# Half of the second layer's key projection placed inside the first layer's attention, with a new order of weight loads and of the work behind it

**Profile.** The page is one execution under the profiler, slowest core; times in us unless marked ns, Lnnn a source line. Parts: engine busy times, 40 slices in busy tenths (PEclk is TensorE's granted clock), DMA queues, the critical chain, the costliest instruction groups (busy, mean ns, idle before and its releaser), DMA issues.

```text
span 263.9 us, 6896 instructions; the slowest of 8 cores (259.4 to 263.9 us)
## 1 busy us (share of the span) xinstructions
PE 230.6 (87%) x2872; PEld 175.0 (66%) x2872; DVE 199.0 (75%) x367; ACT 182.0 (69%) x368; POOL 68.3 (26%) x88
## 2 busy tenths in 40 slices
PE   5788999848869999999996899999988798778894
PEld 1456545537646568999996787978854576553582
DVE  2658735765885996599979999996969799955541
ACT  3479537886985565788968979886773899853230
POOL 1100795595820010000000000000069999000000
PEclk9799999995999999999999999999999999999999
DMA  7993679999991477299999999999997000000001
GB/s 180 279 325 127 153 155 312 166 183 394 358 363 46 144 236 211 57 299 368 322 308 349 335 324 356 315 335 354 248 233 197 1 2 2 0 4 0 0 2 31
DMA packets 10173, 53.28 MB, mean 202 GB/s; under 512 B 1640, under 2 KB 1768, under 8 KB 4638
## 3 DMA queue, kind: packets, MB, share of 16 engines
q1 hardware_dynamic: 10142, 52.84, 66.3%
HBM read 48.20 MB, written 0.20 MB: 183 GB/s over the span
## 4 chain that ended last, share of the span: by engine, by line
PE 51%; DVE 20%; DMA 11%; SPq 9%; ACT 4%; issue 3%; POOL 1%; POOLq 0%; ACTq 0%
PE psum L580 36%; DVE shared L1228 7%; DMA Kst<-KT 6%; SPq L467 5%; DMA stage<-in_wq 5%; DVE negmax L1311 5%; PE psum L828 3%; PE psum L775 3%; PE psum L705 2%; DVE KT L1228 1%; ACT shared L1050 1%; ACT shared L1060 1%; PE psum L693 1%; SPq L449 1%; PE psum L717 1%
## 5 line engine op out<-in xcount | busy, mean ns | idle before, releaser
L995 ACT ACTIVATE W<-stage 128x512 f16<-128x512 f32 x112 | 62.9, 623 | 9.1 <-DMA stage<-in_w 5.6
L1228 DVE SCALAR_TENSOR_TENSOR W<-stage,W 128x512 f16<-128x512 f32 x96 | 61.8, 702 | 7.9 <-ACT W L995 7.5
L549 POOL TENSOR_TENSOR rstd<-ve,mhalf 100x1 f32<-100x1 f32 x4 | 3.0, 747 | 145.2 <-DVE ve L1260 127.6
L1311 DVE TENSOR_REDUCE negmax<-psum 100x1 f32<-100x722 f32 x32 | 28.7, 901 | 11.2 <-PE psum L693 11.2
L580 PE MATMUL psum<-ctxH,W 128*128 128x361 f16 x192 | 33.5, 328 | 3.2 <-DVE ctxH L1480 3.1
L580 PE MATMUL psum<-xT,W 128*128 128x100 f16 x672 | 32.5, 207 | 3.3 <-issue 2.4
L580 PEld LDWEIGHTS psum<-xT,W 128*128 128x128 f16 x672 | 31.2, 97 | 4.2 <-issue 2.5
L528 POOL TENSOR_TENSOR W<-stage,W 128x512 f16<-128x512 f32 x28 | 33.3, 1190 | 2.3
L705 PE MATMUL psum<-small,shared 100*128 100x100 f32 x192 | 25.2, 270 | 9.3 <-DVE shared L1228 7.5
L580 PE MATMUL psum<-W,ctxH 128*128 128x512 f16 x144 | 32.9, 379 | 0.0
L705 PEld LDWEIGHTS psum<-small,shared 100*128 100x128 f32 x192 | 20.3, 149 | 17.5 <-issue 14.6
(11 more groups left out here) (138 smaller groups left out, 321.4 us busy)
## 6 DMA issues: line engine op xcount, KB each, us to landing
stage<-in_w SPq DMA_DIRECT2D x32, 1024.0 KB, 9.1
Kst<-KT SPq DMA_DIRECT2D x48, 90.2 KB, 6.9
W<-in_w SPq DMA_DIRECT2D x3, 1024.0 KB, 20.8
stage<-in_wq SPq DMA_DIRECT2D x2, 1024.0 KB, 11.7
stage<-in_wv SPq DMA_DIRECT2D x2, 1024.0 KB, 10.6
stage<-in_wo SPq DMA_DIRECT2D x2, 1024.0 KB, 13.0
shared<-in_ctx SPq DMA_DIRECT2D x4, 361.0 KB, 7.7
stage<-in_wk SPq DMA_DIRECT2D x4, 256.0 KB, 6.5
```

Of the source, the lines that this page charges most:

```text
L995: nc.scalar.activation(out[:, 0, :], src, copy, scale=W_SCALE)\
L1228: return v.scalar_tensor_tensor(out, src, scale, high, ALU.mult, ALU.subtract)
L1311: v.tensor_reduce(negmax[0:TQ, h:h + 1], psum[0:TQ, 2 * (h % 2):2 * (h % 2) + 2, 0:HALF_K], AX.XY, ALU.max, negate=True).then_inc(maxed[la ...
```

**Old kernel.**

| what | before |
|---|---|
| median of 3 runs | 265.59 us |
| the profiled execution, its own time | 265.76 us |
| its span, slowest core (core 3) | 263.9 us |
| spans of the eight cores | 259.4 to 263.9 us |
| granted clock, core 3 / medians of the two dies | 0.981 / 0.993 and 0.997 |
| busy share TensorE, VectorE, ScalarE, GpSimd | 87%, 75%, 69%, 26% |
| chain that ended last, by engine | PE 51%, DVE 20%, DMA 11%, SPq 9%, ACT 4% |

**Reference program.**

```python
x = x + xattn0(layernorm(x), ctx)     # 16 heads of 32, no bias
x = x + ffn0(layernorm(x))            # 8 experts of 1024, silu, top 2 by sigmoid(logit + bias),
                                      # gates normalised by their sum
x = x + xattn1(layernorm(x), ctx, ctx)  # q, k, v and output projections with bias
x = x + ffn1(x)                       # 8 experts of 128, gelu, own layernorm scale and bias per expert, top 1

def xattn(q_in, kv):                  # 512 -> 16 heads x 32
    q, k, v = q_in @ Wq.T + bq, kv @ Wk.T + bk, kv @ Wv.T + bv
    p = softmax(q @ k.T / sqrt(32))   # 100 x 722 for each head
    return (p @ v) @ Wo.T + bo
```

**Modification.** The unit of the second layer's key weights moves from place 6 of the stream to place 4, and is split by ScalarE and VectorE instead of ScalarE and GpSimd. Key parts 0 to 3 are computed inside the first attention, each in two halves in neighbouring steps (from steps 4, 6, 8 and 12), in PSUM banks 7 and 6; the first half of part 4 is done in its last step. Parts 4 to 7 follow behind, some cut in halves around the transposes and the gate. The four unsplit units are queued behind units 7, 8 and 9 of the stream, where three of them stood ahead of unit 7 and one behind it. The second twelve stack transfers of the first layer go ahead of unit 6, and the first twelve of the second layer go as one block behind unit 10. ScalarE and VectorE split the tail's twenty pieces at other points, and VectorE's norm chain comes first in the order.

```diff
--- before.py
+++ after.py
@@ -64,7 +64,7 @@
     w1, w2 = ([(name, None, half) for half in range(2)] for name in ("w1_1", "w2_1"))
     last = [("wq1", None, 0)] + w1 + [("wo1", None, 0)] + w2
     rest = [unit for unit in rest if (unit[0][:2], unit[1]) not in RAW_STEPS]
-    return first + rest[:2] + [("wk1", None, 0)] + rest[2:] + last
+    return first + [("wk1", None, 0)] + rest + last
 
 
 STREAM = weight_stream()
@@ -124,7 +124,7 @@
 PIECES = C
 PIECE = UNIT // PIECES
 WAY = {n: "plain" for n in range(NS)}
-WAY.update({n: "deep" for n in [4, 5, 6, NS - 3]})
+WAY.update({n: "deep" for n in [5, 6, NS - 3]})
 WAY.update({n: "alone" for n in [3, NS - 2, NS - 1]})
 POOLED = ("pool", "deep", "alone")
 
@@ -177,9 +177,9 @@
                 for p, (name, e) in enumerate(FFN_STEPS) if name == "w1"}
 REST_PIECES = {p: STEP_PIECES[p][PIECES * (p == EARLY_STEP) + len(GATED_PIECES.get(p, ())):] for p in range(NSTEPS - 1)}
 
-TAIL_AT = (2, 3, 2, 1, 1, 1, 2, 1, 2, 5)
-
-ATT0_AT = (0, 0, 1, 1, 2, 1, 1, 1, 1, 1, 1, 1, 1, 0, 0, 0, 0, 0)
+TAIL_AT = (2, 2, 1, 1, 1, 3, 10)
+
+ATT0_AT = (0, 2, 2, 1, 1, 1, 1, 1, 1, 1, 1, 0, 0, 0, 0, 0, 0, 0)
 assert sum(STEP_PIECES, []) == pieces_of(AFTER_TAIL, NS - 3)
 
 
@@ -343,7 +343,9 @@
         X_ATT0, X_FFN0, X_BO, X_ATT1, X_END = 1, 2, 3, 4, 5
 
 
-        FIRST_STACK, SECOND_STACK, STACKS = 12, NS - 4, 4
+        FIRST_STACK, SECOND_STACK, STACKS = 10, NS - 4, 4
+
+        RAW_AT = {7: (0,), 8: (1,), 9: (2, 3)}
 
         V1_AT = {8: [0], 10: [1], 12: [2]}
 
@@ -357,14 +359,18 @@
 
         GATES_SET, MASK_SET = 13, 5
         STEPS = NH + 3
-        NORMALISE_AT = 12
+        NORMALISE_AT = (11, 12)
+
+
+        FIRST_PART = {4: 0, 6: 1, 8: 2, 12: 3, NH + 1: 4}
+        SECOND_PART = {s + 1: u for s, u in FIRST_PART.items() if u < 4}
         HALF_OUT_AT = 15
 
         def key_bank(layer, u):
 
             if layer == 0:
                 return u if u < 4 else J_BANK + u % 2
-            return u % 3
+            return (O_BANK + 1, O_BANK + 1, O_BANK + 1, O_BANK, 0, 1, 0, 1)[u]
 
         FIRST_KEYS = (0, 2, 1, 3)
 
@@ -462,7 +468,7 @@
                 if i % 12 == 0:
                     sp.wait_ge(k_lo[layer], 4 * pair + 4)
                     if layer == 1:
-                        sp.wait_ge(scores[0], NH)
+                        sp.wait_ge(scores[0], 8 * pair + 8)
                 at = 8 * pair + 2 * j
                 sp.dma_start(Kst[32 * r:32 * r + 32, at:at + 2, :].rearrange("p h n -> p (h n)"),
                              KT[32 * j:32 * j + 32, r % 2, 2 * pair:2 * pair + 2, :].rearrange("p g n -> p (g n)"))\
@@ -485,17 +491,16 @@
             sp.dma_start(rowc[0:TQ, :], a["rows"].partition_broadcast(TQ)).then_inc(rows_in, 16)
             load(4)
             load(5)
-            load(6)
             for i in range(12, 24):
                 stack_k(0, i)
-            for k in range(3):
-                load_raw(k)
+            load(6)
             for n in range(7, NS):
                 load(n)
-                if n == 7:
-                    load_raw(3)
-                if n >= FIRST_STACK:
-                    for i in range(min(12, STACKS * (n - FIRST_STACK)), min(12, STACKS * (n - FIRST_STACK + 1))):
+                if n in RAW_AT:
+                    for k in RAW_AT[n]:
+                        load_raw(k)
+                if n == FIRST_STACK:
+                    for i in range(12):
                         stack_k(1, i)
                 if n >= SECOND_STACK:
                     for i in range(min(24, 12 + STACKS * (n - SECOND_STACK)), min(24, 12 + STACKS * (n - SECOND_STACK + 1))):
@@ -614,29 +619,36 @@
                         if c == C - 1:
                             ins.then_inc(k_ps[0], 1)
 
-            def keys(layer, u):
+            def keys(layer, u, parts=(0, 1)):
 
                 g, half = u // 2, u % 2
                 if layer == 0:
                     if u >= 6:
                         pe.wait_ge(k_lo[0], u - 1)
-                else:
+                elif 0 in parts:
                     if u == 0:
                         unit_ready(pe, ATT_UNIT[layer][0])
-                        pe.wait_ge(probs[0], NH)
+                        pe.wait_ge(v_lo[0], KT_TILES)
                         pe.wait_ge(bias_hi, 3)
                         pe.wait_ge(bias_lo, 1)
-                    if u >= 3:
-                        pe.wait_ge(k_lo[1], u - 2)
+                    if u == 1 or u == 2:
+                        pe.wait_ge(k_lo[1], u)
+                    if u == 3:
+                        pe.wait_ge(norm_chain[0], 2)
+                    if u == 4:
+                        pe.wait_ge(probs[0], NH)
+                    if u >= 6:
+                        pe.wait_ge(k_lo[1], u - 1)
                 out = psum[:, key_bank(layer, u), 0:HALF_K]
                 cols = slice(g * P, (g + 1) * P)
                 ks = slice(half * HALF_K, (half + 1) * HALF_K)
-                if layer == 1:
+                if layer == 1 and 0 in parts:
                     mm(out, padB[:, 1, cols], ones[:, 0:1].broadcast_to([P, HALF_K]), start=True, stop=False)
-                for c in range(C):
+                for c in [c for part in parts for c in (2 * part, 2 * part + 1)]:
                     ins = three(out, [tuple(att_w(layer, 0, s, c)[:, cols] for s in range(2))],
                                 [tuple(ctxH[:, s, c, ks] for s in range(2))], layer == 0 and c == 0, c == C - 1)
-                ins.then_inc(k_ps[layer], 1)
+                if 1 in parts:
+                    ins.then_inc(k_ps[layer], 1)
 
             def vals(layer, t):
 
@@ -711,6 +723,8 @@
                 if h == 0:
                     pe.wait_ge(v_lo[layer], KT_TILES)
                 pe.wait_ge(pt_lo[layer], 2 * h + 2)
+                if layer == 0 and h == 8:
+                    pe.wait_ge(k_lo[1], 3)
                 half, k = h // 8, h % 8
                 for t in range(KT_TILES):
                     for s in range(2):
@@ -723,6 +737,8 @@
                 for s in range(STEPS):
                     if s < NH:
                         score(layer, s)
+                    if layer == 0 and s in SECOND_PART:
+                        keys(1, SECOND_PART[s], (1,))
                     if 2 <= s < NH + 2:
                         probs_transpose(layer, s - 2)
                     for h in values_at(layer, s):
@@ -735,12 +751,14 @@
                         vals(1, KT_TILES - 1)
                     if s == HALF_OUT_AT:
                         output_transpose(layer, 0)
-                    if layer == 0 and s >= NH + 1:
-                        keys(1, s - NH - 1)
+                    if layer == 0 and s in FIRST_PART:
+                        keys(1, FIRST_PART[s], (0,))
 
             def output_transpose(layer, half):
 
                 pe.wait_ge(attn_rows[layer], half + 1)
+                if layer == 0 and half == 0:
+                    pe.wait_ge(k_lo[1], 4)
                 for k in range(2):
                     c = 2 * half + k
                     last = nc.tensor.transpose(psum[:, (HALF_OUT_BANK, T_BANK)[half], k * TQ:(k + 1) * TQ],
@@ -784,8 +802,8 @@
 
             def hidden(e):
 
-                if e < 2:
-                    pe.wait_ge(k_lo[1], 2 * C - 2 + 2 * e)
+                if e == 1:
+                    pe.wait_ge(k_lo[1], 2 * C)
                 if e >= 2:
                     pe.wait_ge(h_act, e - 1)
                 if e == 0:
@@ -927,16 +945,16 @@
             for t in range(EARLY_V0):
                 vals(0, t)
             attend(0)
+            keys(1, 4, (1,))
             output_transpose(0, 1)
-            keys(1, 2)
+            keys(1, 5, (0,))
             output_product(0, 1)
-            keys(1, 3)
-            keys(1, 4)
+            keys(1, 5, (1,))
+            keys(1, 6)
             norm_transpose(1)
-            keys(1, 5)
+            keys(1, 7, (0,))
             gate(0)
-            keys(1, 6)
-            keys(1, 7)
+            keys(1, 7, (1,))
             for p, (name, e) in enumerate(FFN_STEPS):
                 (hidden if name == "w1" else output)(e)
                 if p == 0:
@@ -1067,6 +1085,8 @@
                         vals_high(0, EARLY_V0 + s - 1)
                     if layer == 1 and s == 2:
                         vals_high(1, KT_TILES - 1)
+                    if layer == 0 and s in SECOND_PART:
+                        keys_high(1, SECOND_PART[s])
                     if s >= 2:
                         probsT_high(layer, s - 2)
                     if s < NH:
@@ -1154,29 +1174,22 @@
                 vals_high(0, t)
             attend(0)
             split(tail_pieces(0))
-            keys_high(1, 0)
+            keys_high(1, 4)
+            out_high(0, 1)
             split(tail_pieces(1))
-            keys_high(1, 1)
-            out_high(0, 1)
+            keys_high(1, 5)
             split(tail_pieces(2))
-            keys_high(1, 2)
+            keys_high(1, 6)
             split(tail_pieces(3))
+            norm_high(1)
```

(51 more changed lines are left out.)

**After the run.** New time over old: 0.9903, so faster.

| | before | after |
|---|---|---|
| median, range (20 runs each) | 265.94 us, 263.46 to 267.56 | 263.13 us, 261.35 to 264.98 |
| ratio | | 0.9903, 95% interval 0.9879 to 0.9927 |
| profiled execution: span of the slowest core | 263.9 us | 259.5 us |
| its spans, median of the eight cores | 259.8 us | 258.0 us |

A forecast was written before the change was run, and what follows sets the result against it. It took the first attention as bound by short engine round trips with TensorE idle, and the stage behind it by TensorE. Gain 7.5 − 1 − 1 = 5.5 us of 265.6; forecast 260.2 us, range 257.4 to 263.6.

The forecast's parts named there:

- the wait for the keys shrinks: First attention: the wait for stacked keys, 3.67 us, shrinks as one megabyte no longer stands ahead of them; no separate gain.
- The attention ends 0 to 2 us later: First attention: steps with a half part grow by up to 1 us each; its end comes 0 to 2 us later.
- a unit might be awaited in a late step: First attention: the unit now queued behind the stack transfers may be awaited in step 7; no size of its own.
- The feed-forward starts 7 to 8 us earlier, counted from the attention's end: Stage between attention and feed-forward: with four key parts gone, the feed-forward starts 7 to 8 us earlier.
- four key parts of 8.5 us in all: Stage behind the attention: four of eight key parts leave it, some 8.5 us with their bias products.
- a chain that outlasts the key parts: Ahead of the feed-forward: a chain from sum of heads to rows takes some 10 us; 3.5 key parts fit under it.
- One microsecond given back: Feed-forward: it needs its weights sooner; slack and shorter tail cover most of the shift, and 1 us is lost.
- slack of VectorE and the DMA: Feed-forward's start: VectorE idle 3.9 of 7 us and transfers at 0.32, which with 2 us of key lows covers most of the shift.
- The way to the other side: First attention: all eight half parts become added length (8 us) and weights come no sooner, 267 us; slower had chance 0.07.

**Why the prediction missed: the right way, half the size, and another cause.**

The main cause of the gain is not the moved keys. It is one exchange in SyncE's queue: twelve small transfers of stacked keys, needed by the ninth head's scores, now stand ahead of a 1 MB weight load instead of behind it. Made alone in the kernel before, that exchange gave 262.70 us against 265.87, a ratio of 0.9890 (0.9849 to 0.9930). The whole change gave 0.9903 (0.9879 to 0.9927), and the new order of loads without a single moved key part 0.9904 (0.9866 to 0.9943). The changed kernel without that exchange was not run. The prediction had the exchange in it (the wait for the keys shrinks) but gave it no gain of its own: it laid the whole gain to the moved keys.

- **Why the exchange counts.** The time is that of the slowest core. Before, two of eight cores reached the ninth score with the transfers not landed and waited 3.67 and 1.77 us. Behind the longer wait the granted clock was 0.60 over 8 us, so mostly 1.2 of 2.4 GHz, with scores of 0.82 us instead of 0.49; that slow stretch cost hardly anything here, as from the ninth score to the last values the core took 22.3 us and one without the wait 22.2. These cores took 263.9 and 261.0 us, the six others 259.4 to 260.1. With the exchange no core waited, and over many executions the slowest core took 259.6 us in the mean instead of 262.9, the median core 258.1 instead of 259.3, the fastest 257.3 instead of 257.1. That the gain sits in the slowest cores fits; the waits themselves are known only from one profiled execution of each kernel. When only the unsplit units were moved in the queue, the waits stayed in two cores (3.17 and 3.27 us) and those were the slowest. The Trainium skill, "DMA: Bandwidth & Descriptors", section "Queues, rings and completion order", says that on each DMA engine descriptors are consumed in ring order; the trace agrees, as the transfers took 8.7 to 11.1 us from issue to landing with the megabyte behind them and 11.2 to 12.7 us with it ahead.
- **"The attention ends 0 to 2 us later": the step that failed.** The sum took 1 us for it. In the medians of the cores it ended 3.5 us later (79.05 to 82.5 us), and against the kernel with the new load order alone 5.0 us later (77.5 us). The eight key halves take 8.0 us from start to start. The prediction laid them into idle time that it read off one core, the slowest, and 3.67 us of that idle time were there only because the transfers were late, in two cores of eight. In an ordinary core the room was 0.3 to 0.9 us a step, and a half takes 0.92 or 1.07. On cores without an odd wait the halves and their copies cost 4.1 us of the attention: 3.5 for the products (the kernel without them gets that back) and 0.6 for the copies on ScalarE and VectorE. And that is net of 0.9 us won at its very end, where half a key part stands ahead of the last values instead of a whole one. Read on the slowest core alone the term seems to hold, 82.8 us before and 84.3 after, but that is luck: counted from the first score, the first of these was 3.9 us above the undisturbed cores of its kernel and the second 2.5 us above those of its own.
- **A wait that was not foreseen in its place.** It was said that a unit might be awaited in a late step, and it was the key unit in an early one. Its first pieces are split in step 1, and in four of eight cores it had not landed: ScalarE waited 1 to 2.2 us (in a fifth core 0.3 us, without effect; 1.11 us on the slowest core, 2.26 us on one core with the load order alone), the value tiles behind it came late, and TensorE stood idle for 1.8 to 2.1 us, where it was 1.1 in the other cores. In three of the four the clock fell behind that wait: in the slowest core the granted clock was 0.57 from 52 to 56 us, and six products took 2.02 us instead of 1.08. The ninth score came 1.7 us later there than the late tile alone accounts for (2.52 us behind an undisturbed core, counted from the first score, of which the tile made 0.85); in the fourth core, whose tile was the latest but whose clock stayed, it came late by the tile's 1.9 us and no more. So slow clock, which cost 0.1 us in the kernel before, cost 1.7 here; with the load order alone, without halves to compute, it was 0.8 and 1.2 us on the two cores that had it there. These three cores are the slowest after (259.3 to 259.5 us), the fourth took 257.9. The trouble of the slowest cores was traded for a smaller one. The Trainium skill, "HBM Reference", section "Specifications (TRN2)", says that the two cores of a pair share a memory's bandwidth, about 358 GB/s each; the transfers ran at 324 to 343 GB/s in the steady feed-forward of the changed kernel (121 to 141 and 141 to 165 us, all cores), a little below that figure, which agrees, and that such sharing makes some cores late is not shown here.
- **"The feed-forward starts 7 to 8 us earlier, counted from the attention's end": right in size.** That stage went from 18.8 to 11.7 us in every core, 7.1 us. But not four key parts of 8.5 us in all left it: three and a half did, 7.0 us at 2.0 each, as the first of the four had stood ahead of the last values. Nor does a chain that outlasts the key parts show: TensorE is idle for 0.65 us of the 11.7, where it was 0.57 of 18.8, so the stage is still filled with its work.
- **"One microsecond given back": 1.8 us, and in another place.** Before the unsplit output products TensorE waits 1.33 us, because ScalarE has ten split pieces ahead of the first silu; from hidden to output products it takes 13.7 us instead of 12.2. With five of them moved behind the silu that wait was gone, but more idle time appeared later; whether time is saved by it stays open. That slack of VectorE and the DMA at the feed-forward's start would take up the shift came true in part: in its first seven microseconds VectorE is busy for 5.21 us instead of 3.08, but the DMA share is 0.39 after 0.32.
- **The sum as measured**, at the feed-forward's end and in medians: 3.5 us later at the last values, 7.1 won behind them, 1.5 lost ahead of the output products and 0.3 in the rest, which leaves 1.8 us (185.9 to 184.2). So of the 5.5 us of the forecast's sum (which gives 260.1 us, where 260.2 was written), 2.5 went in the attention's term, 0.4 in the stage behind it and 0.8 in what is given back. Against the load order alone the moved keys gain 0.6 us there (184.8 to 184.2). Over many executions the median and the fastest core show the same 0.6 us (257.9 against 258.5, 255.6 against 256.2) and the slowest none (261.1 against 260.7), though these are different series, between which the kernel before itself differs by 0.9 us in its median core. In the time nothing is left of it. An earlier start is worth having: with the moved products left out the attention ended 4.8 us earlier (3.5 on undisturbed cores) and the feed-forward 3.9 us, at 259.56 us in all. So the gain of the moved keys was lost ahead of the output products, mainly in the attention itself.
- **The way to the other side** that the prediction named, all halves as added length, was the better guide to that term: half of it (4.1 of 8.0 us) came true.

What is left unsettled: taken core by core, the feed-forward from the output products on is shorter in four of these kernels than in the one profiled execution of the kernel before (76.2 us in the median): 74.9 with the load order alone, 74.7 with the unsplit units alone, 75.2 with the exchange alone and 75.5 with the whole change; with the products cut it is 76.4. Which weight arrives earlier there was not isolated, and a part of it may be that execution. The exchange and the move of the unsplit units gave 0.9890 and 0.9947 alone and 0.9904 together with the early key unit. The early key unit was not run alone. The traces show both sides of it: on undisturbed cores the attention is 0.8 us shorter with it (42.5 to 41.7 us), and in four of eight cores its late arrival holds up a value tile.

**What to carry to other kernels.**

When a program runs on eight cores and the slowest counts, read every core's span and its longest waits before reading room or cost off one: idle time on the profiled core may be the very accident that made it slowest, and is no room for other work. In one queue, small transfers that a waiting engine needs go ahead of bulk loads that are only needed later; that exchange in the queue gave by itself as much as the whole rebuilt schedule. Work laid between the steps of a loop with short round trips costs about what exceeds each step's own gap (here gaps of 0.3 to 0.9 us against halves of 0.92 to 1.07, with copies on two other engines, and 5.0 us for eight of them), so cut it to the size of the gaps, and start a split of a loaded unit only in a step at which the latest core has it.

**What was not expected of the hardware.**

The same program shows two kinds of cores in one profiled execution. With the new load order alone, cores took 255.4 to 255.9 us (three of them) or 259.2 to 260.3 us (five), on both dies. The five are those in which a value tile came late in the attention (TensorE idle for 1.3 to 2.1 us instead of 1.1), with a mean granted clock of 0.980 to 0.993, against 0.999 to 1.000 on the three. The last values came at 77.2 to 81.2 us on the five and at 76.5 to 76.8 us on the three, so a part of the 4 us is there at that point and the rest comes in the feed-forward; on core 6, with 0.4 us there and 3.3 us at the end, nearly all does. What makes a core one or the other was not found. In the six other executions of that kernel the spans lie between 254.9 and 261.2 us without such a gap, so the two groups may be this execution's.

A slow clock can follow a short idle time, and need not. In the kernel before, every core stands idle for 0.79 and 0.92 us in two late steps of the attention; in three of the six cores without a late transfer the clock fell there, to a mean of 0.72 from 71 to 77 us, and their attention takes 43.2 us, against 42.5 in the other three. In the changed kernel three cores fell to half speed behind idle times of 1.8 to 2.1 us and a fourth, with 2.1 us, did not.
